# First pass of a state-space mixer: step sizes through placed weights, the first batch's softplus and sums inside the loop, and the mixer's set-up inside it too

## The edit

- The step-size weights become the stationary operand: a tile of 128 columns with zeros but for the 8 columns of the weights is sliced so that step j of a batch fills rows of its own of one PSUM tile (64 rows x 512 tokens). A step is 2 matmuls of 512 columns in place of 16 of 8 columns. Per batch, ScalarE copies the 64 rows and TensorE turns them in 4 transposes.
- The softplus and the sums go by batch on 128x256 tiles. Those of batch 0 are spread over steps 8 to 15; batch 1's follow the loop.
- The stores go by batch; the rows of ones and the experts' padding rows (before: first transfer of the mixer) are stored at step 8.
- The set-up block and the priming block are gone: their copies, memsets and most increments stand in the loop. The mixer's GpSimd makes the rest of the increments.
- Six buffers for x in place of 4, three for h in place of 2.

```
-        w_dt = sb("w_dt", [P, KD, H])
+        w_dt = sb("w_dt", [P, KD, 2 * ROWS_DT - H])
+        head = sb("head", [EROWS, H, P])
...
                 def project_dt(n):
+                    b, j = divmod(n, MSTEPS)
+                    place = slice((MSTEPS - 1 - j) * H, (MSTEPS - 1 - j) * H + ROWS_DT)
                     pe.wait_ge(hT_done, KD * (n + 1))
+                    for k in range(KD):
+                        last = pe.matmul(DT_ROWS[b][0:ROWS_DT, :], w_dt[:, k, place], hT[n % HBUF][:, k, :],
+                                         start=(j == 0 and k == 0), stop=(j == MSTEPS - 1 and k == KD - 1),
+                                         skip_group_check=True)
+                    last.then_inc(dt_ps, 1)
+
+                def turn_dt(b):
+                    pe.wait_ge(taken_rows, b + 1)
...
                     for c in range(MT):
-                        chunk = n * MT + c
-                        for k in range(KD):
-                            last = pe.matmul(DT[:, chunk * H:(chunk + 1) * H], hT[n % 2][:, k, c * P:(c + 1) * P],
-                                             w_dt[:, k, :], start=(k == 0), stop=(k == KD - 1))
-                    last.then_inc(dt_ps, 1)
+                        last = pe.transpose(by_chunk[:, :, c, :], dt_rows[b][:, c * P:(c + 1) * P],
+                                            ident[0:ROWS_DT, 0:ROWS_DT])
+                    last.then_inc(dt_turned, 1)
...
                     project_dt(n)
-                pe.wait_ge(a_done, 1)
-                for n, m in enumerate((ones[:, :], upto[:, :], after_raw[:, :])):
-                    pe.matmul(SUMS[n][:, :], m, a[:, :], start=True, stop=True).then_inc(sums_ps, 1)
...
+                    if n == 8:
+                        turn_dt(0)
+                    if n == 12:
+                        sum_up(0)
+                    if n == 14:
+                        turn_sums(0, 0)
+                        turn_sums(0, 1)
+                turn_dt(1)
+                sum_up(1)
+                turn_sums(1, 0)
+                turn_sums(1, 1)
...
+                    if n == 2:
+                        act.wait_ge(c_in, CONSTS)
+                        for src, dst in ((after_raw, after), (far_raw, far), (ones, ones_out)):
+                            act.activation(dst[:, :], src[:, :], ACT.Copy).then_inc(rounded, 1)
+                    if n == 3:
+                        act.wait_ge(head_in, 16)
+                        for c in range(CH):
+                            act.activation(ends_i[c][:, :, :], head[:, :, :], ACT.Copy)
...
+                    if n == 8:
+                        take_rows(0)
+                        act.activation(negA[:, :], negA[:, :], ACT.Exp).then_inc(negA_done, 1)
+                    if n == 10:
+                        exp_size(0)
+                    if n == 13:
+                        exp_sums(0)
+                    if n == 15:
+                        take_rows(1)
+                        pieces_hi(0)
+                exp_size(1)
+                exp_sums(1)
+                pieces_hi(1)
...
-                softplus()
+                    if n == 10:
+                        argument(0)
+                    if n == 11:
+                        quotient(0)
+                    if n == 12:
+                        series(0)
+                        step_sizes(0)
+                    if n == 14:
+                        split_steps(0)
+                pieces_lo(0)
+                argument(1)
+                quotient(1)
+                series(1)
+                step_sizes(1)
+                split_steps(1)
+                pieces_lo(1)
...
+                    if n == 8:
+                        sp.dma_start(xs_dram[NE * CAP:ROWS, :], t["pads"][NE * P:2 * NE * P, :]).then_inc(c_in, 16)
...
+                store_pieces(0, range(PIECES))
+                store_pars(0)
+                store_pieces(1, range(PIECES))
+                store_pars(1)
...
-        set_in = sem("set_in")
-        with nc.Block() as block:
-            @block.sync
-            def _(sp):
-                sp.dma_start(dec[0][0:EROWS, 0, :, :], t["minus_head"]).then_inc(set_in, 16)
...
-        prime(counts)
...
-                sp.dma_start(xs_dram[NE * CAP:ROWS, :], t["pads"][NE * P:2 * NE * P, :]).then_inc(spare, 16)
```

More of the change, by code:

```diff
@@ L76, in sem, with clear_semaphores @@
         return taken[-1]
-    def prime(counts):
-        with nc.Block() as block:
-            @block.sync
-            def _(sp):
[L83 to L96, removed]
+    def clear_semaphores(first=0):
         nc.all_engine_barrier()
-        nc.clear_and_free_semaphores(taken)
+        nc.clear_and_free_semaphores(taken[first:])
         nc.all_engine_barrier()
-        taken.clear()
+        del taken[first:]
     with ctx:
@@ L120, in tables @@
             return expert_tiles
-        mixer(nc, sem, prime, clear_semaphores, tables, t, mod, gate_b_row, gate_ln, ident, minus_half, bank, run, h_dram, h2_dram, par_dram,
+        mixer(nc, sem, taken, clear_semaphores, tables, t, mod, gate_b_row, gate_ln, ident, minus_half, bank, run, h_dram, h2_dram, par_dram,
               cs_dram, x2_dram, xs_dram)
@@ L144, in prepare_tokens @@
 def prepare_tokens(nc, sem, t, mod, gate_b_row, gate_ln, ident, minus_half, bank, win, wout, wglu, after, far, convw,
-                   convb, skip_w, glub, route_consts, h_dram, par_dram, cs_dram):
+                   convb, skip_w, glub, route_consts, counts, ends_i, state, xc, best, run, h_dram, par_dram, cs_dram,
+                   xs_dram):
     GROUPS = NB * MSTEPS
-    CHUNKS = NB * SEQ // P
+    CHUNKS = SEQ // P
     ALL = CHUNKS * H
-    XBUF = 4
+    ROWS_DT = MSTEPS * H
+    XBUF = 6
+    HBUF = 3
+    PRIMED = -(-len(counts) // 8)
     with ExitStack() as ctx:
@@ L177, in prepare_tokens @@
         rs = two("prs", [P, MT])
-        hT = two("phT", [P, KD, MGROUP])
-        v, size, u, s, s2, acc, dt, a = (sb(f"dt_{n}", [P, ALL]) for n in range(8))
-        pars = sb("pars", [P, NB * STEPS, PARS, CH * H])
+        hT = [sb(f"phT{n}", [P, KD, MGROUP]) for n in range(HBUF)]
+        dt_rows = two("dt_rows", [ROWS_DT, MGROUP])
+        v, size, u, s, s2, acc, dt, a = (two(f"dt_{n}", [P, ALL]) for n in range(8))
+        pars = two("pars", [P, STEPS, PARS, CH * H])
         whole, coarse, fine = v, acc, size
[L182 to L186, removed]
+        sums = two("sums", [P, PIECES, ALL // P, P], F32R)
+        DT_ROWS = bank[4], bank[5]
+        DT = bank[6], bank[0]
+        SUM0 = bank[6][:, ALL:2 * ALL], bank[1][:, 0:ALL]
+        SUM12 = bank[7], bank[2]
+        TURNED = (bank[4], bank[7]), (bank[3], bank[4])
         MOD_COLS = bank[5]
@@ L205, in prepare_tokens @@
         negA_done = sem("p_negA")
-        stored = [sem(f"p_stored{n}") for n in range(2)]
+        stored = [sem(f"p_stored{n}") for n in range(HBUF)]
+        taken_rows = sem("p_taken_rows")
+        dt_turned = sem("p_dt_turned")
+        head_in = sem("p_head_in")
+        zeroed = sem("p_zeroed")
         link = sem("p_link")
@@ L247, in store, with store_pieces, store_pars @@
                     sp.dma_start(rows(h_dram[0], n).rearrange("s p k t -> p k s t"),
-                                 hT[n % 2][:, :, :].rearrange("p k (s t) -> p k s t", t=GROUP)
-                                 ).then_inc(stored[n % 2], 16)
+                                 hT[n % HBUF][:, :, :].rearrange("p k (s t) -> p k s t", t=GROUP)
+                                 ).then_inc(stored[n % HBUF], 16)
+                every = cs_dram.rearrange("b s c p h i -> (b s c p) h i")[:, H, :]
+                def store_pieces(b, queue_pieces):
+                    ends = cs_dram[b].rearrange("s c p h i -> (s c) p h i")
+                    for p in queue_pieces:
+                        sp.wait_ge(piece_done, PIECES * b + p + 1)
+                        for g in range(ALL // P):
+                            sp.dma_start(ends[g * P // H:(g + 1) * P // H, p, 0:H, :],
+                                         sums[b][:, p, g, :].bitcast(F32)).then_inc(c_in, 16)
+                def store_pars(b):
+                    sp.wait_ge(pars_done, PARS * (b + 1))
+                    sp.dma_start(par_dram[:, b].rearrange("p s n c h -> p (s n c h)"),
+                                 pars[b][:, :, :, :].rearrange("p s n c -> p (s n c)")).then_inc(c_in, 16)
                 sp.dma_start(c_col[:, :, :], t["c_col"]).then_inc(cond_in, 16)
@@ L266, in _ @@
                     store(n)
[L267 to L282, removed]
+                    if n == 8:
+                        sp.dma_start(xs_dram[NE * CAP:ROWS, :], t["pads"][NE * P:2 * NE * P, :]).then_inc(c_in, 16)
+                        sp.wait_ge(rounded, 3)
+                        for m in range(NB * STEPS * CH * PIECES // P):
+                            sp.dma_start(every[m * P:(m + 1) * P, :], ones_out[:, :].bitcast(F32)).then_inc(c_in, 16)
+                store_pieces(0, range(PIECES))
+                store_pars(0)
```

(195 more changed lines are left out.)

67 lines of the change are left out of this document (16 added, 51 removed).

## The program it belongs to

```
h   = _layernorm(x) * (1 + ca) + sa
zxbcdt = h @ W_in
dt  = softplus(zxbcdt[..., -8:] + dt_bias)      # 8 heads: the step sizes
A   = -exp(A_log)
...
dA  = exp(dt * A)                               # decay of each step, head by head
h_t = h_{t-1} * dA + dt * x_t * B_t
y_t = h_t @ C_t
```

## The kernel as it stood

| | |
|---|---|
| time, median of 3 runs (lowest to highest) | 1898.64 us (1896.55 to 1900.88) |
| profiled execution: its time, its span | 1901.73 us, 1899.9 us |
| PE, DVE, ACT, POOL busy over the span | 85%, 70%, 59%, 52% |
| 42 to 54 us (steps 4 and 5): PE, DVE, ACT busy; PE clock | 6.30, 9.55, 2.71 of 12 us; 0.50 |
| 120 to 140 us (after step 15): PE, DVE, ACT busy; PE clock | 7.07, 14.34, 2.75 of 20 us; 0.58 |
| 150 to 160 us: PE, DVE, ACT, POOL busy | 0, 0, 0.26, 1.19 of 10 us |
| 200 to 215 us (mixer): PE busy; PE clock | 14.01 of 15 us; 1.00 |

### Profiler output for the unedited kernel

One profiled execution on the slowest core, in us unless ns is written; L12 is line 12 of the kernel. 1 busy time (PEld: TensorE's weight loads), 2 busy tenths in 40 slices (PEclk: granted clock), 3 DMA queues, 4 the chain that ended last, 5 costly groups with the idle time before them and its releaser, 6 DMA issues. The chain is left out here.

```text
span 1899.9 us, 36188 instructions
## 1 busy us (share of the span) xinstructions
PE 1612.4 (85%) x10868; PEld 1389.8 (73%) x10868; DVE 1337.1 (70%) x3293; ACT 1113.9 (59%) x2270; POOL 990.0 (52%) x938
## 2 busy tenths in 40 slices
PE   6752899999999999999999999742999999995877
PEld 5751677777787777777777777631999999993554
DVE  6641688888888888888888888534555555553777
ACT  2322576767767676767767676533777777771211
POOL 1200333465656566565656565655666666673332
PEclk8556999999999999999999999855999999996999
DMA  7413010121212212121212121157766666647785
GB/s 255 155 47 118 15 43 32 48 72 61 78 61 74 68 60 76 66 71 64 77 59 78 64 64 67 62 189 207 231 202 213 213 200 212 212 137 300 293 303 210
DMA packets 147626, 240.27 MB, mean 126 GB/s; under 512 B 25500, under 2 KB 94364, under 8 KB 147136
## 3 DMA queue, kind: packets, MB, share of 16 engines
q1 hardware_dynamic: 122096, 168.45, 27.5%
q0 software_dynamic: 25344, 69.50, 10.1%
HBM read 130.51 MB, written 109.48 MB: 126 GB/s over the span
## 5 line engine op out<-in xcount | busy, mean ns | idle before, releaser
L2004 POOL DMA_INDIRECT ys_dram<-byo,bids x272 | 260.6, 958 | 141.2 <-ACT byo L1933 98.2
L1358 DVE SCALAR_TENSOR_TENSOR cv<-xc,convw,cv 128x256 f32<-128x256 f32 x576 | 300.4, 589 | 41.3 <-ACT cv L1218 41.3
L912 POOL DMA_INDIRECT xs_dram<-rows,dest x256 | 264.5, 1033 | 77.7 <-issue 66.9
L1966 DVE TENSOR_TENSOR bff<-bgs,bank 128x256 f32<-128x256 f32 x136 | 57.3, 421 | 148.2 <-ACT bgs L1916 148.2
L133 PE MATMUL bank<-wh,bhh 128*128 x544 | 154.3, 284 | 0.0
L135 PE MATMUL bank<-wh,bhl 128*128 x544 | 153.9, 283 | 0.0
L134 PE MATMUL bank<-wl,bhh 128*128 x544 | 153.7, 283 | 0.0
L133 PE MATMUL bank<-hTh,win_hi 128*128 128x256 f32 x384 | 116.2, 303 | 42.6 <-POOL hTl L1543 39.2
L1257 ACT ACTIVATE xdt<-yy 128x512 f32<-128x512 f32 x64 | 40.3, 629 | 158.7 <-POOL yy L1556 158.7
L1556 POOL TENSOR_TENSOR yy<-yy,zs 128x512 f32<-128x512 f32 x64 | 87.7, 1371 | 70.7 <-DVE yy L1399 70.2
L1933 ACT ACTIVATE byo<-bank,bws 128x256 f32<-128x256 f32 x272 | 114.3, 472 | 17.2 <-PE bank L135 1.4
(11 more groups left out here) (262 smaller groups left out, 5343.8 us busy)
## 6 DMA issues: line engine op xcount, KB each, us to landing
bx<-xs_dram SPq DMA_DIRECT2D x272, 129.0 KB
cy<-ys_dram SPq DMA_DIRECT2D x32, 1024.0 KB, 8.3
px<-in_x SPq DMA_DIRECT2D x16, 512.0 KB
h_t<-phT SPq DMA_DIRECT2D x16, 512.0 KB, 4.0
hT<-h_t SPq DMA_DIRECT2D x32, 256.0 KB
xr<-in_x SPq DMA_DIRECT2D x32, 256.0 KB
x_dram<-xr SPq DMA_DIRECT2D x32, 256.0 KB, 2.0
h_dram<-h SPq DMA_DIRECT2D x32, 256.0 KB, 2.5
```

Source lines behind the costliest of these rows:

```text
L912: pool.indirect_dma_start(out=xs_dram[:, :], out_offset=bass.IndirectOffsetOnAxis(ap=dest[p][:, CH * b + c, k:k + 1], axis=0), in_=rows[b] ...
L1358: dve.scalar_tensor_tensor(cv[b][:, m, :], xc[b][:, m, tap:tap + GROUP], convw[:, m, tap:tap + 1], cv[b][:, m, :], ALU.mult, ALU.add).then ...
L2004: pool.indirect_dma_start(out=ys_dram[:, :], out_offset=bass.IndirectOffsetOnAxis(ap=ids[u % XBUF][:, n:n + 1], axis=0), in_=yo[u % YBUF][ ...
```

## Expected

The prediction took the 59.8 us without overlap between last projection and mixer to count fully, and TensorE at half clock to fill the last steps. Gains 19 + 13 + 1, about 33 us, gave 1866 us, between 1853 and 1880.

## Measured

New time over old: 0.9835, so faster.

The changed kernel took 1870.11 us (median of 4 runs, 1867.76 to 1872.43); the kernel before took 1899.76 us beside it (median of 4, 1896.55 to 1902.91), 29.65 us more. The ratio is 0.9835, with a 95% interval of 0.9819 to 0.9852. The profiled execution took 1871.89 us and its span is 1869.7 us, 30.2 us less than the 1899.9 us of before.

A forecast was written before the change was run, and what follows sets the result against it.

The forecast's parts named there:

- The bare stretch: From the last projection to the mixer's first work on h, 59.8 us without overlap: whatever shortens it comes off the total.
- The chain: Dependent operations after the last projection: 25 us falls to about 15, plus 2 for copying and turning the rows.
- Set-up, barriers and h: Between first pass and mixer: 18.7 us shrink to one barrier and the load of h, about 5.5; gain 13.
- the stretch of the stores: After the last projection: batch 0's stores are issued under the dependent operations, batch 1's end about 5 us behind them.
- The loop: Steps 8 to 15 of the first pass: a gain of about 1 us, both clock possibilities taken together.
- the idle half: VectorE's free time in the last steps of the first pass, said to hold batch 0's 11 us of work.
- the two cases: Last steps: clock stays half, no matmul gain, TensorE 5 us more; or returns to 1.00 (slightly likelier), gaining 6.
- its way to a slower kernel: Batch 0's waits stall steps 8 to 15, padding rows delay x and h: 40 us against 32 gained, 1906; slower 0.03.

## Afterwards

### Why the prediction came out right, and where it did not

Below, the loop means steps 8 to 15 of the first pass, the chain the dependent operations behind it (softplus and sums of the step sizes), and batch 0's work the softplus and sums of the first batch.

The main cause of the 29.65 us: the stretch in which no two stages overlapped, from the last projection of the first pass to the mixer's first work on h, fell from 59.8 to 28.9 us. No single part of the change carries it. With the set-up and priming blocks put back alone the kernel took 1878.71 us (ratio 0.9876 against the changed kernel's 0.9835, about 7.8 us); with the padding rows put back alone 1874.73 us (about 5.1 us, with h landing after 8.6 instead of 2.55 us); with the small matmuls put back and batch 0's work moved behind the loop together 1879.87 us (about 8.9 us, with the loop back at 43.69 and the chain at 24.6 us, where the kernel before had 43.69 and 25.2). Some 7.6 us more, between the chain's end and what follows it, are read from the two traces alone (15.9 us before, 8.3 after): the stores of batch 0 and of the rows of ones no longer stand there. They were not undone by themselves, so this share is not shown by experiment.

**The bare stretch comes off the total: right.** It was 59.8 us and the prediction left 27.5 of it (22 up to the set-up, 5.5 beyond); 28.9 are left. What was taken out of this path of one thing after another, 30.9 us, came off the total nearly whole (29.65 us).

**The chain: right within 1 us.** Forecast 17 us with the turning of rows, measured 18.1. It did not halve, since an operation on 256 columns took 0.42 us and one on 512 took 0.69. "VectorE: DVE Perf Modes" of the Trainium skill, in its section on the errata, gives (N + 151)/0.96 ns for an elementwise float32 operation on two tensors of N columns; by it the estimate is 691 and 424 ns, and the trace agrees, with about 690 and 424 ns. Half the data saves 39%, not half.

**Set-up, barriers and h: right.** A gain of 13 us was forecast for the 18.7 us from the mixer's set-up block to its first work on h (157.2 to 175.9 us before). By the traces the set-up and priming blocks took 10.3 us and the wait of h behind the padding rows 5.8, together 16. The forecast had counted the barrier that remains on this side; it lies in the stretch of the stores instead, which came out longer than forecast by about as much.

**The loop: the step that failed.** The prediction said that batch 0's 11 us on VectorE "fit into the idle half", and that with the clock back at 1.00 the loop would gain some 6 us. The clock did come back for the most part (1.00, 0.76 and 0.95 in the three windows from 78 to 114 us, 0.50 before), but the loop gained only 1.95 us. At full clock TensorE has no more than 2.9 us of work in a step while VectorE has 3.3, so there is no idle half left: VectorE was busy 11.30 of 12 us from 90 to 102 us, and TensorE waited 10.5 us for it in steps 9 to 15. With batch 0's work moved behind the loop these waits were 0.6 us and the loop took 28.98 us, not 41.74: the whole 12.8 us had been on the path.

For a clock that stays at 0.50 the prediction counted about 5 us of batch 0's work on TensorE, and nothing for VectorE, whose idle half was to hold the rest. The nearest run has the small matmuls put back and the clock at 0.50 all through the loop: it took 51.31 us, 7.6 more than before the change, 4.5 of them batch 0's sums on TensorE and 3.1 waits for VectorE. That this step did little harm to the total is luck: the two cases were mixed to a gain of 1 us, near the 1.95 measured, and the reason was not right.

**The parts do not add up one by one.** Batch 0 moved behind the loop alone: 1872.18 us, some 2 us lost, with intervals that overlap. Small matmuls put back alone: 1876.07 and 1869.52 us in two series, whose profiled executions differ in the clock. Both: 1879.87 us. The slow loop left VectorE idle beside a half-clock TensorE (0.97 us busy from 102 to 114 us with both put back). The wide matmuls remove that time; batch 0's work put into it gained about as much only where the clock rose, and 1.4 us where it stayed at 0.50.

**What was not foreseen:** 2.6 us given back in the mixer's first step of the profiled execution, where two groups of matmuls took 2.05 and 1.89 us, at half clock, in place of 1.10 and 1.02. The forecast named, as its way to a slower kernel, that the padding rows would hold up the loop; with them taken out of it the loop was 41.86 us, with them 41.74, so they cost it nothing.

### What to carry to other kernels

Look first for stretches in which engines follow one another across a stage's border, and take out blocks, barriers and big transfers queued ahead of the first load; this passes on nearly whole (7.8 of 9.3 us here). Before work is hidden beside a bound engine, ask whether another part of the change loosens that bound: the idle time of its neighbours goes with it, and two gains from the same idle time count once. Count also what the hidden work puts on the bound engine itself (7.6 us of loop here, against 9.0 taken off behind it). Undo such parts one by one and together; one by one, each of the two here seemed worth between nothing and 4 us.

### What the runs showed of the hardware

TensorE was granted half clock (0.50) while it was busy 12.00 of 12 us with matmuls of 8 columns and their weight loads, and full clock (1.00 from 78 to 90 us) with two matmuls of 512 columns a step, though its records show it busy for 8.12 of those 12 us. "TensorE: Matmul & The Clock Gate" of the Trainium skill, Part 1, says that the clock is throttled by default and released by activity; here the busy share of the records does not tell whether it will be, as 100% at 0.50 shows. Nor do the small matmuls alone bring the low clock: early in the kernel before, at 25.70 us, those of a step ran in 1.85 us, at full clock. They are at half clock (3.42 us) from 39.70 us on, behind a wait of TensorE of 4.78 us, and the clock did not come back before the loop's end.

The same instructions came out either way: in two executions of one kernel, the clock rose behind three matmuls of 256 columns in one and not in the other, and the loop took 45.05 or 51.31 us, the kernel 1868.01 or 1879.55. The same section calls the point of the rise variable from run to run, and the trace agrees with these two. The 6.3 us between the two loops lie behind the point where the clocks part; the rest of the 11.5 us between the two executions is not explained.
